# Patch-token tower with a delta-rule cell: the decays loaded by four transfers a token, key work moved by one tile, a quarter of decay times state on VectorE

**Profile.** The page is one execution under the profiler, slowest core; times in us unless marked ns, Lnnn a source line. Parts: engine busy times, 40 slices in busy tenths (PEclk is TensorE's granted clock), DMA queues, the critical chain, the costliest instruction groups (busy, mean ns, idle before and its releaser), DMA issues. The chain is left out here.

```text
span 1078.3 us, 13389 instructions
## 1 busy us (share of the span) xinstructions
PE 713.6 (66%) x4580; PEld 431.5 (40%) x4581; DVE 361.1 (33%) x743; ACT 290.4 (27%) x593; POOL 351.7 (33%) x339
## 2 busy tenths in 40 slices
PE   6886553555565564655646968886506999999960
PEld 4553221122121221222224747775404666766640
DVE  2565421223222232232336246674510111111113
ACT  1433321222222222222246014452202222222210
POOL 3545433444344343443430266650060000000016
PEclk9988665667677666676777889999557999999995
DMA  7222323333333333333333000000971110000104
GB/s 247 77 78 78 99 102 120 127 123 121 129 121 128 122 121 128 122 127 124 129 92 104 1 11 2 0 0 29 428 291 33 36 31 29 29 29 29 34 25 136
DMA packets 56924, 102.24 MB, mean 95 GB/s; under 512 B 15888, under 2 KB 45360, under 8 KB 51888
## 3 DMA queue, kind: packets, MB, share of 16 engines
q1 hardware_dynamic: 54960, 96.42, 24.5%
q0 software_dynamic: 1920, 5.25, 1.5%
HBM read 77.39 MB, written 24.25 MB: 94 GB/s over the span
## 5 line engine op out<-in xcount | busy, mean ns | idle before, releaser
L545 POOL TENSOR_TENSOR new_state<-beta,state 128x1024 f32<-128x1024 f32 x76 | 178.8, 2355 | 249.7 <-ACT state L552 226.1
L612 PE MATMUL ps<-state,queries_by_group 128*32 128x256 f32 x608 | 74.1, 577 | 174.5 <-ACT o_buf L565 173.3
L590 DVE TENSOR_TENSOR new_state<-new_state,ps 128x1024 f32<-128x1024 f32 x76 | 92.8, 1221 | 285.9 <-PE ps L622 270.4
L552 ACT ACTIVATE state<-new_state 128x1024 f32<-128x1024 f32 x76 | 80.0, 1053 | 118.9 <-DVE new_state L590 118.9
L612 PEld LDWEIGHTS ps<-state,queries_by_group 128*32 128x32 f32 x608 | 21.7, 150 | 208.6 <-ACT o_buf L565 189.5
L1502 POOL DMA_INDIRECT y_rows<-y_slots,slot_hi x10 | 10.1, 1006 | 239.7 <-PEq L57 237.0
L622 PE MATMUL ps<-delta,keys_turned 32*128 32x256 f32 x608 | 80.1, 609 | 7.4 <-DVE delta L585 5.8
L1460 DVE TENSOR_TENSOR hidden<-ps,gate 128x352 f32<-128x352 f32 x52 | 27.3, 525 | 165.3 <-ACT gate L1444 165.3
L1404 PE MATMUL ps<-expert_wd,hiddenT 128*128 (+1 forms) x312 | 76.8, 388 | 1.0 <-ACT hiddenT L1437 1.0
L565 ACT ACTIVATE o_buf<-ps 128x512 f32<-128x512 f32 x38 | 22.6, 596 | 201.0 <-DMA o_full<-o_buf 200.3
L1391 PE MATMUL ps<-expert_wg,xT_tile 128*128 x208 | 71.5, 467 | 0.6 <-ACT xT_tile L1428 0.6
(11 more groups left out here) (204 smaller groups left out, 1098.1 us busy)
## 6 DMA issues: line engine op xcount, KB each, us to landing
beta<-beta_rows SPq DMA_DIRECT2D x38, 1024.0 KB
o_full<-o_buf SPq DMA_DIRECT2D x38, 256.0 KB, 16.9
expert_wd<-in_wd SPq DMA_DIRECT2D x1, 6144.0 KB
expert_wg<-in_wg SPq DMA_DIRECT2D x8, 704.0 KB
expert_wu<-in_wu SPq DMA_DIRECT2D x8, 704.0 KB
tok_x<-in_xT SPq DMA_DIRECT2D x10, 384.0 KB, 5.0
x_slots<-empty_slot SPq DMA_DIRECT2D x1, 3328.0 KB, 11.8
x_tile<-x_slots SPq DMA_DIRECT2D x26, 128.0 KB, 2.1
```

Of the source, the lines that this page charges most:

```text
L545: pool.tensor_tensor(Tb[a][:], beta[t % AHEAD][:, HALF * W * a:HALF * W * (a + 1)], S[a][:], ALU.mult).then_inc(t_ready[a], 1)
L552: act.activation(S[a][:], Tb[a][:], ACT.Tanh).then_inc(s_ready[a], 1)
L590: dve.tensor_tensor(tb, tb, ps[:, U:U + HALF, W * a:W * a + W], ALU.subtract).then_inc(a_ready[a], 1)
L612: mm = pe.matmul(ps[32 * b:32 * b + 32, O, W * a:W * a + W], columns(qbd, t, HALF * a + b), S[a][:, W * b:W * b + W], start=True, stop=True)
```

**Old kernel.**

- median of 3 runs: 1083.39 us (1083.36 to 1085.43)
- the profiled execution's own time: 1080.05 us
- its span: 1078.3 us
- TensorE matmul busy: 713.6 us (66%)
- VectorE busy: 361.1 us (33%)
- ScalarE busy: 290.4 us (27%)
- GpSimd busy: 351.7 us (33%)
- GpSimd's products of decays and state (L545): 76 of 2355 ns, from 128.2 to 552.0 us
- mean granted TensorE clock: 0.795

**Reference program.**

```python
kn = k / (jnp.linalg.norm(k, axis=-1, keepdims=True) + 1e-06)
def step(S, inp):
    k, v, q, beta = inp                       # beta = sigmoid(x W_beta + b_beta)
    retrieved = jnp.einsum('bhij,bhj->bhi', S, kn)
    delta = v - retrieved
    S = jnp.tanh(beta[..., None] * S + delta[..., None] * kn[..., None, :])
    Sq = jnp.einsum('bhij,bhj->bhi', S, q)
    out = Sq * jax.nn.silu(Sq)
    return (S, out)
...
h = h + attention(rmsnorm(h, g1))             # then h + moe(rmsnorm(h, g2))
```

**Change tried.** It does three things. (1) `load_beta` issues four transfers, one for each group of 32 partitions, where one transfer covered all 128; the bytes are the same, and the semaphore counts to 64 in place of 16. (2) In the scan GpSimd multiplies decays and state for three of the four images of a half (768 of 1024 columns) and VectorE for the fourth (256 columns), between its masking of the difference and its subtraction; a buffer of decays is free once both halves have been subtracted. (3) In the front stage the second part of the key work (norms, reciprocal, scaling, transposition, spreading by group) and the queries' spreading are done one loop turn later, and the order of the pieces on VectorE, ScalarE and GpSimd is another.

```diff
@@ -86,8 +86,9 @@
 
 def load_beta(sp, beta_rows, beta, t, s, beta_in):
 
-    groups = beta_rows[t // STEPS, :, t % STEPS].rearrange("n (a b) e -> n a (b e)", a=1).broadcast_to([B4, NCELL, B8 * E])
-    sp.dma_start(beta[s][:], groups).then_inc(beta_in[s], 16)
+    for n in range(B4):
+        group = beta_rows[t // STEPS, n, t % STEPS].rearrange("(a b) e -> a (b e)", a=1).broadcast_to([NCELL, B8 * E])
+        sp.dma_start(beta[s][NCELL * n:NCELL * (n + 1), :], group).then_inc(beta_in[s], 16)
 
 
 def front_stage(nc, d, ps, h_all, ident, later, kbd, qbd, v_rows, beta_rows, vrow, beta, S, o_all, zeroed, row_in,
@@ -277,13 +278,16 @@
             def by_token(t, s):
                 return t[:, s].rearrange("q (x h) -> q h x", h=NH_CELL)
 
-            def keys(i):
+            def squares_queries(i):
                 s = i % 2
                 dve.wait_ge(sq_ready, i + 1)
                 dve.tensor_reduce(ss[:, s], sq[:, s].rearrange("p (h j) -> p h j", h=NH_CELL), AX.X, ALU.add).then_inc(ss_ready, 1)
                 if i >= 2:
                     dve.wait_ge(q_out, i - 1)
                 dve.transpose(by_token(qT, s), ps[:, KQ + s, E:]).then_inc(qt_ready, 1)
+
+            def turned(i):
+                s = i % 2
                 dve.wait_ge(nrm_ready, i + 1)
                 dve.reciprocal(kr[:, s, 1], kr[:, s, 0]).then_inc(rn_ready, 1)
                 dve.wait_ge(rn_ready, i + 1)
@@ -293,6 +297,9 @@
                                   ).then_inc(kn_ready, 1)
                 dve.wait_ge(kn_ready, i + 1)
                 dve.transpose(by_token(kT, s), kn[:, s]).then_inc(kt_ready, 1)
+
+            def by_group(i):
+                s = i % 2
                 dve.wait_ge(kt_ready, i + 1)
                 rows = steps_in(i) * B8
                 dve.tensor_tensor(kbd[:, STEPS * i:STEPS * i + steps_in(i)].rearrange("q s b n h -> q (s b) n h"),
@@ -321,14 +328,16 @@
                     if i == 3:
                         dve.wait_ge(wp_in, 64)
                     biased(i - 3)
+                    rest0(i - 3)
+                    turned(i - 3)
                 if i < NT:
                     sums(i)
                 if i >= 3:
-                    rest0(i - 3)
+                    by_group(i - 3)
                 if i < NT:
                     tokens(i)
                 if 2 <= i < NT + 2:
-                    keys(i - 2)
+                    squares_queries(i - 2)
 
         @block.scalar
         def _(act):
@@ -382,23 +391,21 @@
                 act.activation(parts[:, i % V, 1], rest[:, i % V], ACT.Copy).then_inc(p1_ready, 1)
 
             for i in range(NT + 3):
+                if i >= 3:
+                    if i == 3:
+                        act.wait_ge(wp_in, 64)
+                    part0(i - 3)
+                    decays(i - 3)
+                    queries(i - 3)
+                    part1(i - 3)
                 if 1 <= i < NT + 1:
                     copy_out(i - 1)
-                if i >= 3:
-                    part0(i - 3)
-                    decays(i - 3)
                 if 2 <= i < NT + 2:
                     squares(i - 2)
-                if i >= 3:
-                    part1(i - 3)
                 if 1 <= i < NT + 1:
                     silu(i - 1)
                 if i < NT:
                     normalised(i)
-                if i == 2:
-                    act.wait_ge(wp_in, 64)
-                if 2 <= i < NT + 2:
-                    queries(i - 2)
 
         @block.gpsimd
         def _(pool):
@@ -444,17 +451,18 @@
             pool.wait_ge(power_ready, 2)
             added(0)
             for i in range(NT + 3):
+                if i >= 3:
+                    norms(i - 3)
+                    decays(i - 3)
                 if i + 1 < NT:
                     added(i + 1)
                 if i < NT:
                     deviation(i, 0)
+                if i >= 3:
+                    part2(i - 3)
+                if i < NT:
                     deviation(i, 1)
                     offset(i)
-                if i >= 3:
-                    decays(i - 3)
-                    part2(i - 3)
-                if 2 <= i < NT + 2:
-                    norms(i - 2)
 
 
 def same_head(o_full, t):
@@ -474,6 +482,7 @@
 
     HALF = B8 // 2
     W = NH_CELL * NCELL
+    FRONT = (HALF - 1) * W
     U, R, O, KT = 0, 4, 6, 7
     with Mem(nc, "scan") as m:
         sel, mask = const
@@ -485,8 +494,8 @@
         vrow = vrow + [m.sb(f"v_row{s}", [VROWS, E], BF16) for s in range(2, AHEAD)]
         row_in, beta_in = (sems + [m.sem(f"{n}{s}") for s in range(2, AHEAD)] for n, sems in (
             ("row_in", row_in), ("beta_in", beta_in)))
-        r_done, d_ready, u_done, t_ready, a_ready, s_ready, v_done = ([m.sem(f"{n}{a}") for a in range(2)] for n in (
-            "r_done", "d_ready", "u_done", "t_ready", "a_ready", "s_ready", "v_done"))
+        r_done, d_ready, u_done, t_ready, back_ready, a_ready, s_ready, v_done = ([m.sem(f"{n}{a}") for a in range(2)] for n in (
+            "r_done", "d_ready", "u_done", "t_ready", "back_ready", "a_ready", "s_ready", "v_done"))
         o_done, o_out, kt_done, kt_out = (m.sem(n) for n in ("o_done", "o_out", "kt_done", "kt_out"))
         stored = [m.sem("stored0"), m.sem("stored1")]
         block = m.stack.enter_context(nc.Block())
@@ -517,7 +526,7 @@
                 load_values(sp, v_rows, vrow, t, t % AHEAD, row_in)
                 if t >= AHEAD:
                     for a in range(2):
-                        sp.wait_ge(t_ready[a], t + 1 - AHEAD)
+                        sp.wait_ge(a_ready[a], t + 1 - AHEAD)
                 load_beta(sp, beta_rows, beta, t, t % AHEAD, beta_in)
 
             for t in range(2, AHEAD):
@@ -538,12 +547,12 @@
         @block.gpsimd
         def _(pool):
             for t in range(T):
-                pool.wait_ge(beta_in[t % AHEAD], 16 * (t // AHEAD + 1))
+                pool.wait_ge(beta_in[t % AHEAD], 16 * B4 * (t // AHEAD + 1))
                 for a in range(2):
                     if t >= 1:
                         pool.wait_ge(s_ready[a], t)
-                    pool.tensor_tensor(Tb[a][:], beta[t % AHEAD][:, HALF * W * a:HALF * W * (a + 1)], S[a][:], ALU.mult
-                                       ).then_inc(t_ready[a], 1)
+                    pool.tensor_tensor(Tb[a][:, 0:FRONT], beta[t % AHEAD][:, HALF * W * a:HALF * W * a + FRONT], S[a][:, 0:FRONT],
+                                       ALU.mult).then_inc(t_ready[a], 1)
 
         @block.scalar
         def _(act):
@@ -584,6 +593,12 @@
                     dve.wait_ge(r_done[a], t + 1)
                     dve.tensor_tensor(blocks(D[a][:]), blocks(ps[:, R + a, 0:W]), mask[:].rearrange(
                         "q (h i) -> q h i", i=1).broadcast_to([P, NH_CELL, NCELL]), ALU.mult).then_inc(d_ready[a], 1)
+                    dve.wait_ge(beta_in[t % AHEAD], 16 * B4 * (t // AHEAD + 1))
+                    if t >= 1:
+                        dve.wait_ge(s_ready[a], t)
+                    dve.tensor_tensor(Tb[a][:, FRONT:], beta[t % AHEAD][:, HALF * W * a + FRONT:HALF * W * (a + 1)],
+                                      S[a][:, FRONT:], ALU.mult).then_inc(back_ready[a], 1)
+                    dve.wait_ge(back_ready[a], t + 1)
                     dve.wait_ge(u_done[a], t + 1)
                     dve.wait_ge(t_ready[a], t + 1)
                     tb = Tb[a][:].rearrange("q (b m) -> q b m", b=HALF)
```

**Effect.** Change in run time: -18.8%.

The changed kernel takes 879.76 us (median of 4 runs, 878.24 to 883.97) against 1084.41 us before on the same chip: the ratio is 0.8117, 95% interval 0.8085 to 0.8148, some 204 us less. Now and then an execution takes longer at a lower granted clock (1255 us at 0.60 in one execution of the kernel before, 911.5 us at 0.855 in one of the run with the four transfers alone); the ratios leave such executions out.

A forecast was written before the change was run, and what follows sets the result against it. The prediction took the scan, held by its decay transfers at about 11.25 us a token, as the bound. From 1083 us it took 210 for the scan and 11 for the front: 862 us, between 838 and 908.

The forecast's parts named there:

- The cause of the gain: Scan: one transfer of decays, outermost dimension 4, runs on about four of 16 DMA engines; four transfers should use all.
- The size of the scan's gain: Scan: 1.41 MB a token at about 400 GB/s takes 3.5 us; tokens fall from 11.25 to 5.45 us, saving 210 us net.
- 10 us in reserve: Scan: 10 us taken off the saving of about 220 us, for the start and for queueing of stores.
- the old 11.25 us: Scan's time a token before; kept if four transfers still use the same few engines, about 1084 us; same-time chance 0.03.
- The chain through the engines: Scan: what is left once transfers no longer bound it, 5.4 to 5.5 us a token, from 4.86 us without loads.
- The quarter of the product on VectorE: Scan: VectorE's added product, about 0.3 us, fits in 0.87 us idle; GpSimd's shorter product is worth little beside the transfers.
- The front stage: Front: VectorE no longer waits 3.47 us for the norm; 1 to 1.5 us a tile saved, about 11 us in all.
- TensorE's order then takes over: Front: with VectorE's wait for the norm gone, TensorE's order takes over, leaving a gain of 1 to 1.5 us a tile.

**Why the prediction was right, and which term was off.**

**The cause of the gain.** The prediction said that the scan was held by one queue's transfers, not by an engine, because one transfer of 1 MB with 4 as its outermost dimension ran over a few DMA engines. That is shown. With the four transfers put into the kernel before and nothing else changed it took 894.62 us instead of the 1085.43 us measured beside it, 191 of some 204 us; with the single transfer put back into the changed kernel it took 1067.91 us. With four transfers that were cut by columns, each still with 4 groups outermost, the kernel before took 1101.13 us, with the DMA engines 32% busy as before. So the spread over engines is the cause and not the number of transfers. The shares fit this: 32% of 16 engines at 124 GB/s before, 97% at 224 GB/s after. The Trainium skill, "DMA: Bandwidth & Descriptors", section "Why a DMA increments its semaphore by 16 and not by 1", says that a transfer runs on the largest number of engines, 16 at most, that divides the slowest dimension of both its source and its destination, here 4 and then 16; the shares agree, though no row names the engines.

**The size of the scan's gain: the term that was wrong.** The prediction took 1.41 MB a token at about 400 GB/s, 3.5 us, "no longer the bound", from the 428 GB/s of the expert weights. The new scan moved 224 GB/s with its DMA engines 97% busy: 1.41 MB at that rate is 6.3 us, and a token took 6.4 us. The transfers are still the bound; ScalarE still waited 44.5 us for landed stores of the outputs. The prediction had 5.45 us a token and 10 us in reserve for the start and the queueing of stores, so the scan gave 183 us, not 210. The mistake was to carry over a rate from a slice of transfers into 128 partitions to transfers into 32. That the result still fell inside the range of 838 to 908 us is in part luck: the range's upper end stands for some 6.7 us a token by the prediction's own sum, but the prediction named nothing that would make a token so long short of the old 11.25 us.

Why each engine slowed from 24 to 14 GB/s of busy time was tried in two ways, both with rows of the experts' weights loaded in place of the decays, as many bytes. With 128 different rows as the source and still four transfers of 32 partitions it stayed at 230 GB/s, 99% busy and 878.76 us: the shared row is not the reason. With the same rows in one transfer into all 128 partitions the kernel took 843.88 us, and in the front stage, where the decays of the first two tokens are loaded and the scan's chain sets no pace, the rate was 356 GB/s at 0.97 against 212 GB/s at 1.04 in the same 5.4 us. So transfers into 32 partitions each are the reason, as far as a run shows that also had one large transfer where the other had four small ones. The Trainium skill, "SBUF — State Buffer", section "Door 1: The DMA port swizzle (why `[64,N]` ≈ `[32,N]`)", gives about 218 GB/s as the limit for partitions 0 to 31, because these reach 8 of 16 ports, and 436 GB/s for all 128. The 212 to 215 GB/s of the front stage and the 224 to 230 GB/s of the scan, which stores 256 KB with every 1 MB that it loads, lie near the first figure; the 356 GB/s lie between the two. Its section "Can I just issue two DMAs to hit both halves?", says that only one transfer over all 128 partitions reaches every port, and the run with one transfer bears this out in kind.

**The chain through the engines.** The prediction took 5.4 to 5.5 us a token once transfers no longer hold, from the 4.86 us of the last tokens. The nearest measurement is the run with one transfer into 128 partitions, 5.2 us a token at full granted clock, with no wait for a landed store above 1.1 us. The term was close, 0.2 to 0.3 us too long, but the changed kernel never got there.

**The quarter of the product on VectorE.** The prediction took about 0.3 us for it, said that it fits into 0.87 us of VectorE's idle time, and called it worth little beside the transfers. It took 0.41 us at its shortest and 0.45 us at the median. With the whole product back on GpSimd the kernel took 884.09 us, ratio 0.8131 (0.8082 to 0.8180) against 0.8117 (0.8085 to 0.8148): no difference can be told. It could not be worth much: the transfers set the pace, and where they did not, at the end of the scan, subtractions followed each other at 2.49 us after and at 2.43 us before.

**The front stage.** The prediction gave 1 to 1.5 us a tile and 11 us in all. Measured: a tile takes 9.3 us, not 10.8, and the scan's first product starts 16.5 us earlier. Each tile was right at the upper end, the sum was low by 5 us. With the other two parts taken out one at a time the start of the scan stayed at 111 to 112 us, and with the four transfers alone it was 128.4 us, so this is the reordering's own. VectorE's wait for the norm did fall, from 3.47 to 0.63 us. That TensorE's order then takes over, as the prediction said, is not shown: TensorE was busy for 7.6 of the 9.3 us of a tile (7.4 of 10.8 before) and still waited for ScalarE's normalised tokens. The error of 27 us in the scan was made smaller by these 5 us, which is luck, and 880 us fell inside the range though not on 862.

**What to carry to other kernels.**

Where a stage waits and no engine is busy, put the DMA engines' share beside their rate: a low share with full queues can mean that a transfer is confined to few engines by its outermost dimension, and reshaping that dimension can be worth more than any work moved between engines. After such a change, divide the rate by the share again: a share near 1 at half the rate known from another stage can mean that the transfers now meet each other at their destination, and one transfer over all 128 partitions is then the next thing to try. For decays with only four different rows that would need the rows repeated in DRAM before they are loaded; that was not tried, and the 843.88 us do not hold what the repeating would cost.

**What the runs showed of the hardware.**

- How long a byte keeps a DMA engine busy depended on how the transfer was laid out. From the middle of the scan, rate over share: 388 GB/s before (124 over 0.32), 366 with four transfers by columns, 231 GB/s in the changed kernel, 232 with different rows in four transfers, 306 with one transfer into 128 partitions, which came to 367 in the front stage (356 over 0.97). The few engines of before each ran at 24 GB/s, close to the 25 of the expert weights (394 GB/s at 0.97 from 750 to 785 us); that they did not slow each other was not explained by any run.
- VectorE's new product (128 x 256, two operands in SBUF) takes 412 ns at its shortest, 452 at the median and 2040 at its longest. Of the 76, 39 took more than 0.44 us, and each of these began while GpSimd's product ran, as in this timeline of the changed kernel:

```profile
261.81 1.82 POOL L554 TENSOR_TENSOR new_state<-beta,state 128x768 f32<-128x768 f32 x1 [0.94 <-ACT state L561]
...
263.31 0.59 DVE L599 TENSOR_TENSOR new_state<-beta,state 128x256 f32<-128x256 f32 x1
```

  It starts 0.32 us before GpSimd's product ends at 263.63 us and ends 0.27 us after that; wherever the trace shows the end of GpSimd's product by itself, the long ones ended 0.27 to 0.29 us after it. The other way round, GpSimd's product at 139.30 us, begun 0.02 us after VectorE's, took 2.05 us, not 1.82. The Trainium skill, "SBUF — State Buffer", section "SBUF: two separate sides", describes a pair of ports that the two share, so that of a GpSimd operation and a VectorE operation with two operands in SBUF the later one waits until the other has ended; these times agree, but for the part of VectorE's 0.41 us that did not have to wait. The kernel with the whole product on GpSimd, which has no such stretch, took 884.09 us against 879.76, so no cost of it can be told.
- The granted clock was higher where TensorE was busier in the scan (54%, 76% and 83% of the time): 0.68 of full speed in the scan before, 0.89 after, 1.00 in the run at 5.2 us a token. Eight matrix products of the outputs took 1.08 us at the lower of the two levels (1.2 GHz) and 0.64 us at the higher (2.4 GHz).
